# TensorE's branch around the adjT low-half passes: one around the rest of its program, in place of one in each step

**Profile.** The page is one execution under the profiler, slowest core; times in us unless marked ns, Lnnn a source line. Parts: engine busy times, 40 slices in busy tenths (PEclk is TensorE's granted clock), DMA queues, the critical chain, the costliest instruction groups (busy, mean ns, idle before and its releaser), DMA issues.

```text
span 529.1 us, 10366 instructions
## 1 busy us (share of the span) xinstructions
PE 476.5 (90%) x3358; PEld 435.7 (82%) x3358; DVE 465.0 (88%) x1290; ACT 413.5 (78%) x771; POOL 387.8 (73%) x526
## 2 busy tenths in 40 slices
PE   5756897999899999999999998999999998999963
PEld 4755786999898998989898898979898898889943
DVE  5999976999898989999899998999899988999636
ACT  4868866898689868897789967888789967997642
POOL 4455763986599767996699766997699767877653
PEclk9969998999999999999999999999999999999988
DMA  8671212011132111311122111321232011300112
GB/s 282 273 280 50 81 42 79 21 42 21 61 99 82 42 34 68 109 53 22 61 100 81 41 46 57 99 61 22 61 100 81 2 28 73 101 2 1 40 41 80
DMA packets 25049, 38.61 MB, mean 73 GB/s; under 512 B 9377, under 2 KB 9505, under 8 KB 24994
## 3 DMA queue, kind: packets, MB, share of 16 engines
q1 hardware_dynamic: 24994, 37.92, 22.4%
HBM read 29.49 MB, written 8.42 MB: 72 GB/s over the span
## 4 chain that ended last, share of the span: by engine, by line
DVE 30%; PE 22%; DMA 18%; POOL 11%; ACT 9%; issue 8%; SPq 1%; POOLq 0%; ACTq 0%; DVEq 0%
PE bank_att L968 10%; DMA s_rows_d<-s 8%; DMA s2b<-s_rows_d 6%; PE bank_acc L1012 5%; DVE score L799 5%; DVE pt_lo L811 4%; DVE score L790 4%; PE bank_mix L968 3%; PE bank_pt L1005 3%; DMA xT_sb<-xT_d 3%; ACT score L575 3%; POOL elu L417 2%; POOL xs_lo L387 2%; DVE gt_lo L754 2%; POOL x1s_lo L421 2%
## 5 line engine op out<-in xcount | busy, mean ns | idle before, releaser
L968 PE MATMUL bank_att<-h_hi,pt_hi 128*128 128x256 f32 x512 | 147.0, 287 | 11.6 <-DVE pt_lo L811 8.5
L968 PE MATMUL bank_att<-h_lo,pt_hi 128*128 128x256 f32 x512 | 144.9, 283 | 0.0
L968 PE MATMUL bank_att<-h_hi,pt_lo 128*128 128x256 f32 x512 | 144.9, 283 | 0.0
L968 PEld LDWEIGHTS bank_att<-h_hi,pt_hi 128*128 128x128 f32 x512 | 97.2, 190 | 23.4 <-DVE elu L820 10.4
L968 PEld LDWEIGHTS bank_att<-h_lo,pt_hi 128*128 128x128 f32 x512 | 97.3, 190 | 1.5
L968 PEld LDWEIGHTS bank_att<-h_hi,pt_lo 128*128 128x128 f32 x512 | 97.3, 190 | 0.0
L790 DVE SCALAR_TENSOR_TENSOR score<-score 128x1024 f32<-128x1024 f32 x64 | 82.3, 1287 | 13.5 <-ACT score L575 13.3
L421 POOL TENSOR_TENSOR x1s_lo<-elu,x1s_hi 128x256 fp32r<-128x256 f32 x64 | 66.1, 1032 | 35.1 <-ACT x1s_hi L600 29.7
L1005 PE MATMUL bank_pt<-ident,score 128*128 128x128 f32 x512 | 68.9, 277 | 22.0 <-DVE score L777 20.9
L811 DVE TENSOR_TENSOR pt_lo<-bank_pt,pt_hi 128x512 fp32r<-128x512 f32 x128 | 82.1, 680 | 3.6 <-ACT pt_hi L589 2.0
L575 ACT ACTIVATE score<-s2b,s 128x1024 f32<-128x1024 f32 x64 | 73.6, 1149 | 12.0 <-DMA s2b<-s_rows_d 11.9
(11 more groups left out here) (156 smaller groups left out, 1115.9 us busy)
## 6 DMA issues: line engine op xcount, KB each, us to landing
x<-x_d SPq DMA_DIRECT2D x32, 256.0 KB, 2.8
out_d<-x SPq DMA_DIRECT2D x32, 256.0 KB, 2.0
xT_sb<-xT_d SPq DMA_DIRECT2D x26, 256.0 KB, 2.7
adj_sb<-adj_d SPq DMA_DIRECT2D x8, 512.0 KB, 4.8
adj_sb<-adjT_d SPq DMA_DIRECT2D x7, 512.0 KB, 5.3
s2b<-s_rows_d SPq DMA_DIRECT2D x7, 512.0 KB, 4.3
x<-xT_d SPq DMA_DIRECT2D x6, 256.0 KB, 4.0
x<-adjT_d SPq DMA_DIRECT2D x1, 512.0 KB, 11.0
```

The costliest lines, as they stand in the source:

```text
L968: mm = pe.matmul(bank, lhs[l](p), rhs[r](p), start=first and j == 0, stop=last and j == len(passes) - 1, skip_group_check=skip)
```

**Timings so far.**

- median of 3 runs: 532.68 us (530.24 to 533.6)
- profiled execution: 530.92 us, span in the trace 529.1 us
- TensorE busy: 476.5 us (90%)
- VectorE busy: 465.0 us (88%)
- ScalarE busy: 413.5 us (78%)
- GpSimd busy: 387.8 us (73%)
- granted TensorE clock, mean: 0.98

**Task.**

```python
h = einsum('bnc,cf->bnf', x, W)                    # 8 batches, 1024 nodes, 256 features
s1, s2 = h @ a[:F], h @ a[F:]
e = leaky_relu(s1[:, :, None] + s2[:, None, :], 0.2) * adj
att = softmax(e, axis=2)
x = layernorm(x + elu(att @ h + beta * h))
deg = adj.sum(axis=1)
norm_adj = adj * rsqrt(deg)[:, None] * rsqrt(deg)[None, :]     # 0 where deg is 0
out = layernorm(x + norm_adj @ (x @ W1) + bias)
```

**Change tried.** TensorE's program up to step 6 stands as it was. Then the wait and the register load, which stood in step 7 after its transposes, come ahead of step 7, and the rest of the program stands twice: once with the adjT_lo passes, under a branch for a value other than 0, and once without them, under a branch for 0. Inside the steps there is no branch any more. The other engines' programs are the same.

```diff
-        def steps(eng, step):
+        def steps(eng, step, first=None, last=None):
...
-            for g in range(-T // 2, (B + 1) * T):
+            for g in range(-T // 2 if first is None else first, (B + 1) * T if last is None else last):
                 step(g // T, g // T // 2, g // T % 2, g % T)
...
-            need_rest_value = []
-
-            def add_halves(b, n, halves):
+
+            def add_halves(b, n, halves, rest):
...
-                if n <= 6:
+                if rest:
                     for half in halves:
                         accumulate(x1s_hi, adjT_lo, *half)
-                elif halves:
-                    with pe.If(need_rest_value[0] != 0):
-                        for half in halves:
-                            accumulate(x1s_hi, adjT_lo, *half)
...
-            def step(b, half, u, t):
+            def step(b, half, u, t, rest=True):
...
-                if n == 7:
-                    pe.wait_ge(need_rest_ready, 1)
-                    need_rest_value.append(pe.value_load(need_rest[0:1, 0:1], min_val=0, max_val=1))
...
-                    add_halves(b, n, halves)
+                    add_halves(b, n, halves, rest)
...
-            steps(pe, step)
+            def step_without_rest(b, half, u, t):
+                step(b, half, u, t, rest=False)
+
+            steps(pe, step, last=7)
+            pe.wait_ge(need_rest_ready, 1)
+            need_rest_value = pe.value_load(need_rest[0:1, 0:1], min_val=0, max_val=1)
+            with pe.If(need_rest_value != 0):
+                steps(pe, step, first=7)
+            with pe.If(need_rest_value == 0):
+                steps(pe, step_without_rest, first=7)
```

**Effect.** New time over old: 1.0137, so slower.

| | before | after |
|---|---|---|
| median (lowest to highest) | 532.96 us (530.24 to 533.6, 4 runs) | 539.69 us (538.85 to 540.64, 4 runs) |
| profiled execution, span | 530.92 us, 529.1 us | 539.71 us, 537.9 us |

The ratio is 1.0137, with a 95% interval of 1.0097 to 1.0176: slower by 6.7 us (5.2 to 9.4 us by the interval). The two profiled spans differ by more, 8.8 us.

A forecast was written before the change was run, and what follows sets the result against it. It took TensorE as the fullest engine, VectorE close behind. 0.9 us for the value and 1 to 3 us for the jump were summed as about +2 us, less up to 1 us: 534.3 us, range 529.5 to 538.5 us.

The forecast's parts named there:

- the price of the jump: Ahead of step 7, TensorE's jump over a copy of the remaining program must fetch its target: estimated 1 to 3 us.
- The addition: The prediction's sum of its terms for the whole kernel: about +2 us, less up to 1 us.
- The value needed earlier: Before step 7's attention, TensorE stops for the value's write and load, on the path: 89.75 - 88.83 = 0.9 us.
- The branches in the steps: Between the x1s_hi and x1s_lo passes, branches run ahead of queued matmuls; removing them gains 0 to 1 us.
- The rival for slower: Code of the far copy keeps arriving late, 8 us in all, giving 541 us; slower by over 1% had 0.15.

**Why the prediction was wrong.**

The forecast was 534.3 us in a range of 529.5 to 538.5 us, and the time was 539.69 us. The mechanism, a stop of TensorE ahead of step 7 for the value and for the code at the jump's target, was named; one term of the sum was mis-sized and one was left out.

- **Main cause.** TensorE jumps over the whole unused copy, and its next matmul comes only after the code at the target has been fetched. That matmul belongs to step 7's attention, for which ScalarE then waits 9.23 us where it had waited 2.00 us. From the end of the value's load to that matmul it takes 93.5 to 98.02 us = 4.5 us, with an instruction packet of 17 KB in the middle; with the load as early but no far jump it was 0.5 us. With the two copies in the other order, so that this jump comes at the end of TensorE's program, the loss was gone on another chip (ratio 1.0008, 0.9975 to 1.0041, against 1.0137 and 1.0150 for the changed kernel on its two chips); with the same branch over one step only, the stop ahead of step 7 was 1.79 us in place of 5.45 us, and no instruction packet was moved in it. Over the whole program such jumps bring two packets each: 27 with none, 29 with one, 31 with two.
- **The step that failed: the price of the jump.** The prediction put 1 to 3 us on fetching the target, from the 2.0 to 2.8 us in which the kernel's transfers of 256 KB land (it calls them small). The stop was 4.1 us longer than with the early load alone (5.45 against 1.38 us), and with the slower clock behind it the jump cost 5.8 us. No row priced the jump, and the row chosen was of another thing: it is a transfer alone. Of the 4.5 us, 1.9 us lay ahead of the packet and 2.6 us behind it.
- **The term left out: the clock.** After the stop the granted clock of the next 5 us was 0.61, mostly the lower level (1.2 GHz), and the attention took 4.66 us where it had taken 3.19 us at 1.00. That is 1.5 us more, all of it on the path. The trace before could have warned of it: from 25 to 35 us, where TensorE is busy for only 4.15 of 10 us, the granted clock is 0.66 and then 0.50.
- **The addition.** The prediction's own terms, 0.9 us for the value and 1 to 3 us for the jump, add to 1.9 to 3.9 us, less up to 1 us; it went on with about 2 us, the low end. The middle would have been about 1 us higher, still inside its range and below the measured time.
- **The value needed earlier: right, a little small.** The prediction said 0.9 us. With the load moved ahead of step 7 and nothing else changed, the stop was 1.38 us and the kernel 2.1 us slower (0.6 to 3.9 us). Between the write of the value and the first matmul lay the semaphore, 0.49 us of load and 0.5 us more. One reading behind the 0.9 us was wrong: of the two engines said to be waiting for this attention only ScalarE was (2.00 us); VectorE had work of its own from 88.9 to 93.4 us.
- **The branches in the steps: right.** The prediction gave them 0 to 1 us in all, because the groups of passes on both sides followed each other at one matmul's pitch. Five steps took 36.20 us with branches and 36.24 us without. On one chip, from a tile's scores just behind step 7 to the last tile's, the kernel with the branches took 380.3 us and three without them 379.4 to 380.3 us. With all branches and the load taken out, the kernel was 1.4 us faster (0.05 to 2.8 us).
- **The sum.** From the last matmul of step 6 to the first transpose of step 7 it took 3.32 us before and 10.31 us after: 7.0 us. (The 10.31 us came out the same on a second chip, and so did the 3.32 us, on a third, with neither load nor branches.) About 1.2 us of it is the early value (4.50 us with the load moved alone); the other 5.8 us is the jump, stop and clock together. The measured loss is 6.7 us on one chip and 6.9 us on the other.
- **The rival for slower.** The prediction's way to 541 us came near in time by luck: it had the copy's code arrive late again and again. The runs show one late arrival; behind it the steps kept their pace (36.24 us for five, 36.20 us before).
- **What stays open.** The 8.8 us between the spans of the two traces (529.1 and 537.9 us) is 3.7 us ahead of step 7, 7.0 us in it and 1.9 us gained back behind it; that the step's 7.0 us and the measured loss of 6.7 us are so close is in part chance. The 3.7 us lies in code that is the same in both, with lower granted clocks at 40 to 60 and 85 to 90 us (0.83 and 0.50 against 1.00 and 0.70). It may be the scatter of runs: four kernels on one other chip, whose code is the same to there, spread over 1.9 us at this point. Or the longer program has a part in it: on a second chip the changed kernel was late again there (90.88 us), without a trace of the kernel before beside it. Against that stands the program of the same length with its copies swapped, which lost 0.4 us (from 1.3 us gained to 2.1 us lost). Not tested either is how far a target must lie before its code has to be fetched: it was not over one step, and was over 29.

**What to carry to other kernels.**

A short branch that an engine runs ahead of its queued work can be nearly free: here over 60 of them (0.05 to 2.8 us with the load) were cheaper than one jump far ahead that the others waited for. Let the case that runs fall through, and put the far jump where nobody waits for that engine. When you price a long stop of TensorE, add the slow matmuls behind it: here 1.5 us on 5.45 us, and nothing on stops of 1.38 to 1.79 us.

**What the runs showed of the hardware.**

- With a taken far jump of TensorE, 4.2 to 4.5 us passed from the end of the load before it to the next matmul (three traces), where 0.5 us passed with no branch there and 0.9 us with a jump over a single step. It was nearly the same over 29 steps as over about twice as many (stops of 5.12 and 5.41 us, load included). A jump taken while matmuls were still queued showed as a stop of 2.71 us.
- Two packets of the instruction queue, 3.1 to 3.4 us apart, mark such a jump in the DMA view, where one every 13 to 25 us is usual. The page counts them too, if the programs compared run the same steps: 27 packets with no far jump and no branches in the steps, 29 with one far jump, 31 with two. The kernel before, with its branches, has 29 as well, so against it the count shows nothing.
- After a stop of 1.38 to 1.79 us in front of the same attention the granted clock was 1.00 (1.00 from 89 to 93 us with the copies swapped, where the stop was 1.56 us); a stop of 5.45 us was followed by 0.61 for 5 us, one of 2.71 us by 0.50 for 2 us (0.80 from 312 to 318 us).
